# Mamba layers with cross-attention: the copy of u one step earlier, and another order of the opening

### Which function is being tuned?

```python
def mamba_block(x, ip_w, cw, cb, xp_w, dtp_w, dtp_b, A_log, Dp, op_w):
    xz = jnp.einsum('bsd,ed->bse', x, ip_w)
    xi, z = jnp.split(xz, 2, axis=-1)
    ...                                   # conv over 4 taps
    xi = jax.nn.silu(conv.transpose(0, 2, 1))
    xdbl = jnp.einsum('bse,fe->bsf', xi, xp_w)
    dt, Bm, Cm = jnp.split(xdbl, [DR_, DR_ + DS_], axis=-1)
    dt = jax.nn.softplus(jnp.einsum('bsr,er->bse', dt, dtp_w) + dtp_b)
    A = -jnp.exp(A_log)
    dA = jnp.exp(dt[..., None] * A)
    dBu = dt[..., None] * Bm[:, :, None, :] * xi[..., None]
    def step(h, t):
        da, dbu, c = t
        h = da * h + dbu
        return (h, jnp.einsum('bes,bs->be', h, c))
    ...
    y = ys.transpose(1, 0, 2) + xi * Dp
    y = y * jax.nn.silu(z)
    return jnp.einsum('bse,de->bsd', y, op_w)
for l in range(L_):
    h = h + mamba_block(rmsnorm(h, norm_w[l]), ...)
```

### What does the change do?

The copy of u for the second group is issued by ScalarE in step 14, between its two decays and ahead of the chunk of that step, instead of at the start of step 15. In the opening the 16 diagonals of the convolution are made after the norm's factors and not before, the norm's multiply is on VectorE, four of the eight chunks of z come after the first half of dt, the silu of z is made after step 8 of unit 0, the exponential of A is made ahead of x_proj's results, and u is written straight into PSUM.

```diff
-    FIRST = [(kind, c) for kind, n in (("ss", 2), ("xi", 2 * ET), ("cv", ET), ("z", 2 * ET), ("xp", 2),
-                                       ("dt", 2 * ET)) for c in range(n)]
+    FIRST = [(kind, c) for kind, cs in (("ss", range(2)), ("xi", range(2 * ET)), ("cv", range(ET)),
+                                        ("z", range(ET)), ("xp", range(2)), ("dt", range(ET)),
+                                        ("z", range(ET, 2 * ET)), ("dt", range(ET, 2 * ET))) for c in cs]
...
         if early(i, 0):
-            lo = (4 + FIRST.index(m) % 4) * BANK
+            at = FIRST.index(m) % 4
+            lo = (at if m[0] == "dt" and m[1] >= ET else 4 + at) * BANK
             return ps[0:part, lo:lo + HALF]
...
-        norm(0)
         over_units(unit)
...
         def copy_u(i, g):
-            act.wait_ge(u_ok, 2 * i + g + 1)
+            act.wait_ge(u_ok, 2 * i + g)
...
         def after_step(k, p, s):
+            if s == 8 and early(k, 2):
+                silu_z(0, 0)
...
-                if s == NS - 1:
-                    copy_u(i, 1)
-                elif s == STEPS - 1 and ahead:
+                if s == STEPS - 1 and ahead:
                     copy_u(i + 1, 0)
                 if go:
                     decay(*nxt, 0)
+                if s == NS - 2:
+                    copy_u(i, 1)
                 for m in todo[:1]:
                     take_chunk(i, p, m)
...
-        conv_diagonals(0, range(ET))
         for m in FIRST:
             if m == ("xi", 0):
                 finish_rstd(0)
+                conv_diagonals(0, range(ET))
             elif m == ("xp", 0):
                 silu_xc(0, 0)
-                silu_z(0, 0)
+                act.wait_ge(a_in, 16)
+                nc.scalar.activation(nega_all[:], nega_all[:], ACT.Exp).then_inc(a_exp, 1)
+                act.wait_ge(a_exp, 1)
+                current_nega(0)
...
         for s in range(LEAD):
             decay(0, 0, s, 0)
             decay(0, 0, s, 1)
-            if s == 0:
-                copy_u(0, 0)
...
-            nc.vector.tensor_tensor(u[:, grp(0), :], d, xc[0][:, grp(0), :], ALU.mult).then_inc(u_ok, 1)
+            for e, done in enumerate((u_tail, u_cp)):
+                nc.vector.tensor_tensor(u_ps[:, T * e:T * e + T], dt[0][:, e, :], xc[0][:, e, :],
+                                        ALU.mult).then_inc(done, 1)
...
+        dve.wait_ge(rstd_ok, 2)
+        nc.vector.tensor_tensor(xn[:], xn[:], h[:, :, 0, :], ALU.mult).then_inc(xn_ok, 1)
         for et in (2, 3):
             conv_first(et)
...
-        copy_u_tail(0, 0)
         over_units(unit)
```

More of the change, by code:

```diff
@@ L789, in scalar @@
                 take_chunk(-1, 1, m)
[L790 to L793, removed]
         for s in range(LEAD):
@@ L849, in copy_u_tail @@
         def copy_u_tail(i, g):
-            dve.wait_ge(u_ok, 2 * i + g + 1)
+            dve.wait_ge(u_ok, 2 * i + g)
             if not (early(i, 1) and g == 0):
@@ L1035, in beside @@
             sp.wait_ge(lay.tail_ok, LAST)
-            sp.wait_ge(lay.u_ok, 2 * LAST)
+            sp.wait_ge(lay.u_ok, 2 * LAST - 1)
             sp.dma_start(cT, ctxT.rearrange("(k p) t -> p k t", p=PC)).then_inc(c_in, 16)
@@ L1385, in square1 @@
                 act.wait_ge(lay.dA_ok, GT * STEPS * LAST)
-                act.wait_ge(lay.u_ok, 2 * LAST)
+                act.wait_ge(lay.u_ok, 2 * LAST - 1)
             act.wait_ge(lay.res_ok, UNITS - B + b + 1)
```

### Where does the old version spend its time?

How to read it: one execution, slowest core, us unless ns; L and a number is a source line. 1 busy time by engine, 2 the same in 40 slices (tenths; PEclk the granted TensorE clock), 3 DMA queues, 4 the chain that set the end, 5 groups by cost and what they waited for, 6 DMA issues and landing times. The chain is left out here.

```text
span 2408.7 us, 22949 instructions
## 1 busy us (share of the span) xinstructions
PE 2148.2 (89%) x6128; PEld 1097.4 (46%) x6128; DVE 2155.7 (89%) x2329; ACT 1613.8 (67%) x2652; POOL 1898.2 (79%) x1202
## 2 busy tenths in 40 slices
PE   7698989898999999899989898989899997777988
PEld 5344535353545454444445353535354543333433
DVE  1799999999999999999999999999999999975552
ACT  4768595868686867777686859586868675433432
POOL 0589898999999898989898989899998989940000
PEclk9798999999999999999999999999999999888999
DMA  2443434544344444444434445443544444400000
GB/s 79 160 154 129 158 138 147 182 144 157 110 186 159 145 145 155 157 158 143 162 139 157 146 142 185 148 149 109 197 157 139 158 139 157 147 35 0 9 9 18
DMA packets 89026, 319.75 MB, mean 133 GB/s; under 512 B 14720, under 2 KB 19264, under 8 KB 88896
## 3 DMA queue, kind: packets, MB, share of 16 engines
q1 hardware_dynamic: 86256, 318.23, 37.6%
q10 hardware_dynamic: 2640, 0.06, 0.1%
HBM read 314.97 MB, written 3.28 MB: 132 GB/s over the span
## 5 line engine op out<-in xcount | busy, mean ns | idle before, releaser
L414 POOL TENSOR_TENSOR arena<-arena 128x1152 f32<-128x1152 f32 x512 | 1349.0, 2635 | 182.8 <-DVE arena L846 182.7
L846 DVE TENSOR_TENSOR_SCAN arena<-arena,ps 128x576 f32<-128x576 f32 x1024 | 1331.0, 1336 | 9.3 <-POOL arena L380 4.4
L506 PE MATMUL ps<-arena,ident 128*128 128x512 f32 x2048 | 1068.1, 636 | 117.6 <-POOL arena L414 109.0
L838 DVE TENSOR_TENSOR ps<-ps,arena 128x576 f32<-128x576 f32 x1024 | 719.7, 749 | 42.9 <-ACT ps L706 42.9
L506 PEld LDWEIGHTS ps<-arena,ident 128*128 128x128 f32 x2048 | 380.1, 197 | 508.6 <-issue 251.7
L698 ACT ACTIVATE arena<-dt,nega 128x575 f32<-128x575 f32 x512 | 379.6, 764 | 0.4
L698 ACT ACTIVATE arena<-arena,nega 128x575 f32<-128x575 f32 x512 | 377.4, 764 | 0.8 <-DVE arena L846 0.5
L496 PE MATMUL ps<-xn,w_in 128*128 128x288 f32 x1024 | 308.2, 428 | 21.5 <-ACT sz L602 14.0
L496 PEld LDWEIGHTS ps<-xn,w_in 128*128 128x128 f32 x1024 | 198.2, 198 | 193.3 <-issue 50.7
L464 PE MATMUL ps<-wexp,conv_diag 128*128 128x288 f32 x992 | 259.8, 405 | 0.0
L380 POOL TENSOR_TENSOR arena<-arena 128x128 f32<-128x128 f32 x512 | 236.5, 462 | 0.1
(11 more groups left out here) (160 smaller groups left out, 1862.3 us busy)
## 6 DMA issues: line engine op xcount, KB each, us to landing
arena<-bc_rows SPq DMA_DIRECT2D x512, 576.0 KB, 4.4
w_in<-in_w_dram SPq DMA_DIRECT2D x4, 1024.0 KB, 5.0
w_out<-out_w_dram SPq DMA_DIRECT2D x4, 512.0 KB, 4.1
arena<-w_dram SPq DMA_DIRECT2D x2, 1024.0 KB, 6.3
outT_dram<-arena SPq DMA_DIRECT2D x8, 256.0 KB, 2.0
h<-xT_dram SPq DMA_DIRECT2D x2, 768.0 KB, 8.8
bc_rows<-rstd SPq DMA_DIRECT2D x16, 72.0 KB, 1.6
h<-xT_dram SPq DMA_DIRECT2D x2, 256.0 KB, 4.9
```

The costliest lines, as they stand in the source:

```text
L414: nc.gpsimd.tensor_tensor(t[:], t[:], row, ALU.mult).then_inc(c_mul, 1)
L506: mm = nc.tensor.matmul(y_ps[:, lo:lo + MAIN], ident[:], st[s % SLOTS][:, e, 0:MAIN], start=n == 0, stop=n == NS - 1)
L838: nc.vector.tensor_tensor(dbu[:, at], u_ps[:, at], Bs[:, s % ROWS, :], ALU.mult).then_inc(dbu_ok, 1)
L846: nc.vector.tensor_tensor_scan(st[s % SLOTS][:, e, :], dA[s % SLOTS][:, e, :], dbu[:, T * e:T * e + T], 0.0, ALU.mult, ALU.add).then_inc(s ...
```

### How long did it take before?

| what | us |
|---|---|
| median of 3 executions | 2406.98 |
| the profiled execution: its time, its span | 2410.63, 2408.7 |
| VectorE busy | 2155.7 |
| TensorE busy | 2148.2 |
| GpSimd busy | 1898.2 |
| ScalarE busy | 1613.8 |
| VectorE multiply of 128x1152 at 66.52 (opening) | 1.36 |
| end of the silu of xc in the opening | 48.89 |
| silu of z in the opening (53.20), and each of the two table loads about it | 2.12, 1.28 |
| first product of the scan phase, last scan | 72.67, 2127.4 |

### What was predicted before the run?

The prediction took VectorE to set the pace through the four layers, each of its pauses reaching the end time. From 2407 us it took 38 for the copy and 7 for the opening: 2362 us, range 2353 to 2380.

### What happened to the run time?

New time over old: 0.9949, so faster.

The changed kernel takes 2395.34 us (median of 4), the kernel before 2408.84 us beside it: ratio 0.9949, 95% interval 0.9935 to 0.9962, so 12 to 13 us faster. The profiled execution took 2398.93 us, its span is 2397.1 us.

The account below looks back on a forecast made before the run.

Parts of the forecast that it names:

- The pace: Four layers: VectorE's scans and products fill nearly every step, and each of its pauses reaches the end time.
- The copy, minus 38 us: Middles of 16 units: issuing the copy of u one step earlier removes 41.3 us of VectorE waiting, minus 38 us net.
- a few back as small new waits: Allowance against the copy's 41.3 us: a few us return as waits for ScalarE or TensorE, leaving minus 38 us.
- The rival that was named: Earlier copy blocks ScalarE, chunk and TensorE late, scans wait about 3 us per unit: 2410 us; slower by over 0.2%: 0.02.
- The opening, 8.2 us, of which 7 kept: Before the layers: earlier norm, z and first copy of u save 8.2 us together; 7 us kept because of silu of z.
- The multiply on VectorE: Opening: the norm's multiply takes 2.61 us on GpSimd where VectorE needs about 1.36.
- half of z moved: Opening: half of z stands ahead of x_proj, which starts at 52.60, and costs some 3.7 us.
- u written straight into PSUM: Opening: the first copy of u, its tail and the pause before the product at 72.67 are worth 1.9 us.
- the diagonals: Opening: 16 diagonals, 4.78 us on ScalarE, stand ahead of the norm; about 1.3 us of them delay it.
- The silu of z in step 8: ScalarE at step 8: silu of z with two table loads, 4.7 us, where first decays were already late; 7 us kept.

### Why was the prediction wrong?

It said 2362 us, in 2353 to 2380, and the kernel takes 2395.34. The direction was right, the size of the main term was not: the 38 us for the moved copy of u. The opening came as forecast.

**Main cause.** At the end of a group two things were late for VectorE by nearly the same amount, and only one had been counted. One is ScalarE's copy of u into PSUM, the other TensorE's last sum of the group, which VectorE's gate (the multiply of the finished sums by silu(z)) needs about two steps later. With the copy in step 15 VectorE lost 2.46 us at the copy and then found the sum ready; with the copy in step 14 it loses nothing there and waits 1.98 us for the sum, and 0.2 to 1.9 us more at the next group's end. Over the layers 39.7 us of waiting for the copy went and 35.8 us of waiting for TensorE came, and a unit in the middle took 127.6 us before and 128.0 us after.

The sum is late because TensorE has no gap in which to catch up. In both kernels it starts the group's last sum 4.5 us after GpSimd has made its input, and in the six steps ahead of it, most with a chunk of eight matmuls, it is busy throughout (22.99 us, where VectorE needs 22.90 for its own six). It entered that stretch late, since up to there it had waited for GpSimd's multiplies; whether lighter work for GpSimd ahead of it would shorten the gate's wait as well was not tested. The Trainium skill, "PSUM — Partial Sum Buffer", section "Engine vs sequencer instructions", says that matmuls start and complete in program order; the trace agrees: the sum that the gate wants starts at 777.78, right behind a chunk of the output projection that had begun at 775.84 and that VectorE did not need.

What shows it is what moves the total. With the copy moved and nothing else the kernel took 2404.11 us against 2406.96, and the gate's wait rose from 9.7 to 43.0 us. With a quarter of TensorE's convolution work left out in units 1 to 15, and VectorE's work unchanged, the changed kernel took 2368.71 us, 26.6 us less, and the gate's wait fell from 46.8 to 14.9 us. The mean of eight units in the middle, one execution of each kernel:

| kernel | us a unit | VectorE busy | VectorE idle | TensorE idle |
|---|---|---|---|---|
| before | 127.6 | 125.1 | 2.5 | 9.6 |
| copy alone moved | 127.6 | 125.2 | 2.5 | 9.6 |
| changed | 128.0 | 125.2 | 2.8 | 9.1 |
| changed, one chunk a step later | 129.8 | 125.4 | 4.4 | 12.5 |
| changed, lighter convolution chunks | 125.9 | 125.2 | 0.7 | 11.5 |

VectorE works 125.1 to 125.4 us in every unit, and the rest of the unit is its waits. TensorE is late at the ends of groups, and yet it has 9 us and more of idle time elsewhere in the unit: it is its place in the order of work that costs, not the sum of its work. In the fourth row a chunk of the output projection was put behind the sum that the gate wants. The gate waited less (25.2 us), but TensorE waited 2.17 us in each unit for ScalarE to empty the one PSUM buffer that both chunks use, VectorE waited 34.8 us for later sums and decays, and the kernel took 2426.56 us, 31.2 us more than the changed one. The Trainium skill, "Perfetto Trace Analysis", section "Matmuls", advises that independent groups of matmuls rotate through different PSUM banks, so that emptying one overlaps the next; the 2.17 us in each unit are what TensorE waited here with two chunks in one buffer.

**The pace.** The prediction started from "each of its pauses reaches the end time", said of VectorE. That VectorE is the fullest engine is borne out (125 of 128 us a unit). What does not follow is that a pause taken away shortens the kernel by its length: the 42.9 us showed that VectorE waited for the copy, not that it would have nothing else to wait for.

**The copy, minus 38 us.** This is the step that failed. The pause went as described (42.9 us to 1.6 us), the gain did not come: moved alone, the copy is worth 2.9 us; on top of the new opening 6 to 7 us (2402.32 to 2395.34). The prediction allowed some 3 us for "a few back as small new waits"; 35.8 us came back. It read the late copy as a matter of ScalarE's order; ScalarE had itself waited 1.82 us for the chunk ahead of it. The rival that was named, a chunk made late by the earlier copy and so a late TensorE, had the engine right and its cause wrong: the copy did not delay TensorE, whose last sum stands 4.5 us after its input with the copy at either place. (By its own terms, half a microsecond lost in each of 16 units and 7 us won in the opening, it gives 2408 us and not 2410.) With lighter convolution chunks the copy in step 14 was worth 11.5 us (2380.23 to 2368.71), so its place does cost something when TensorE is less late.

**The opening, 8.2 us, of which 7 kept.** The traces of the two kernels have 10.0 us at the first product. The multiply on VectorE (2.61 to 1.36 us), half of z moved (3.8 us against 3.7) and u written straight into PSUM (2.0 against 1.9) came as said. The norm's multiply started 2.9 us earlier (20.54, not 23.48), where 1.3 were said for the diagonals. The surplus goes with TensorE's clock and not with the diagonals: the eight matmuls that sum the squares took 3.63 us in the trace before, most of them 0.48 us apart, the spacing of the lower level, and 2.18 us in that of the changed kernel, 0.24 us apart, the spacing of the upper one. With the new opening, the copy in step 15 and one chunk a step later, the trace had them at 3.71 us, though no diagonals ran beside them; there the norm's multiply starts at 22.32 and the first product at 64.37, 8.3 us earlier than before. Over all, the first product stands at 72.67 and 71.33 in two traces of the old opening and at 62.52 to 64.37 in four of the new one, 7 to 10 us earlier, and the forecast of 8.2 lies inside. The eight matmuls in the kernel before, in the changed one and in the one with the chunk later:

```profile
15.66 3.63 PE L496 MATMUL ps<-xn,ones 128*128 128x288 f32 x8 [1.80 <-ACT xn L617]
...
15.60 2.18 PE L497 MATMUL ps<-xn,ones 128*128 128x288 f32 x8 [1.80 <-ACT xn L618]
...
15.85 3.71 PE L497 MATMUL ps<-xn,ones 128*128 128x288 f32 x8 [1.80 <-ACT xn L618]
```

The silu of z in step 8 costs 0.6 us at most in the trace: the lead of 10.0 us is 9.4 at the first unit's middle, 12 to 15 in the next few units, 9.7 at the last unit's middle and 12.05 at its last gates. Timed alone the new opening brought 6.3 us by the ratio, 2402.32 against 2406.96 us, close to the 7 that were kept. That its trace was 10.8 us shorter than that of the kernel before comes from single executions: the one traced lay 2.6 us under its median, the one before 3.7 us above.

### What carries over to other kernels?

Before a wait is priced at its full length, ask what its engine waits for next and how late the maker of that is: follow the other busy engine through the same stretch and look for gaps. If it has none there, as TensorE here ahead of a group's end, a removed pause can come back at the next place where the two meet. The quick test is to make the suspected engine's work in that stretch lighter with everything else unchanged. Busy and idle sums of that engine over the whole kernel do not answer it: TensorE's idle time rose both in the run that was 26.6 us faster and in the one that was 31.2 us slower.

### What did the runs show that was not expected?

- Moving one chunk by one step cost 31.2 us: two chunks share one PSUM buffer, and with ScalarE's silu and two table loads (2.13 and twice 1.28 us) between them TensorE stands for 2.17 us in each unit. VectorE then meets later sums and decays at its scans.
- Waits of VectorE in a unit add up to nearly the same whichever name they carry, and the period of a unit stayed at 127.6 to 128.0 us with the copy at either place; with the chunk moved it was 129.8 us at either place.
- In the opening the granted clock rose at different times in traces of the same instructions. The matmuls that sum the squares start 0.48 us apart up to 18.6 us in the kernel before and 0.24 us apart after that; in the changed kernel, from 15.60 us, they are 0.24 us apart. Shortly after, in both traces, 0.48 us apart goes with a granted clock of 0.50 (the lower level, 1.2 GHz) and 0.24 us with 1.00 (2.4 GHz). The profile prints 1.00 for the eight matmuls in both, but its first record of the clock stands at 18.6 us in the kernel before and at 13.9 us in the changed one. TensorE had run the same sixteen matmuls before them in both. Why the rise came later in one is open; it is worth 1.5 us of what a trace shows for the opening.
- With the copy alone moved, the ten executions tend to follow their mean granted clock: 2398.96 us at 0.959, 2407.84 us at 0.946. With the new opening alone they do not (2399.44 us at 0.951, 2403.7 us at 0.949, 2403.53 us at 0.955). What sets the spread of that run is open.
